# Order of three kinds of tiles written out, and sums placed by a count of the lead of TensorE over VectorE

**Profiler page.** How to read it: one execution, slowest core, us unless ns; L and a number is a source line. 1 busy time by engine, 2 the same in 40 slices (tenths; PEclk the granted TensorE clock), 3 DMA queues, 4 the chain that set the end, 5 groups by cost and what they waited for, 6 DMA issues and landing times.

```text
span 860.4 us, 38584 instructions
## 1 busy us (share of the span) xinstructions
PE 850.4 (99%) x15208; PEld 282.7 (33%) x15208; DVE 822.2 (96%) x731; ACT 751.0 (87%) x5264; POOL 794.8 (92%) x342
## 2 busy tenths in 40 slices
PE   8999999999999999999999999999999999999997
PEld 3333333334333333333233333333333333333332
DVE  7999999999999999999899999999999999999996
ACT  2999999998489999999758999999966999998995
POOL 5999999989999999999999989898999999989996
PEclk9999999999999999999999999999999999999999
DMA  9854564569555557557936655645994666544612
GB/s 346 310 197 148 180 223 166 188 235 329 204 182 197 174 165 239 180 170 246 344 131 207 214 189 171 231 136 168 314 306 147 196 201 213 186 161 160 223 62 94
DMA packets 69734, 174.99 MB, mean 203 GB/s; under 512 B 12849, under 2 KB 13105, under 8 KB 69553
## 3 DMA queue, kind: packets, MB, share of 16 engines
q1 hardware_dynamic: 69264, 172.00, 58.6%
q10 hardware_dynamic: 288, 0.52, 0.2%
HBM read 126.62 MB, written 45.88 MB: 200 GB/s over the span
## 4 chain that ended last, share of the span: by engine, by line
PE 96%; DVE 1%; POOL 1%; issue 1%; POOLq 0%; ACT 0%; DVEq 0%
PE ps L270 61%; PE ps L308 18%; PE ps L282 16%; POOL low L405 1%; DVE low L360 1%; DVE high L360 1%; PE ps L318 0%; POOLq L164 0%; DVE bprod L360 0%; ACT o_blk L420 0%; DVE zeros L342 0%; DVEq L359 0%
## 5 line engine op out<-in xcount | busy, mean ns | idle before, releaser
L405 POOL TENSOR_TENSOR low<-low,high 128x1024 f32<-128x1024 f32 x280 | 661.5, 2386 | 59.2 <-DVE high L360 59.0
L431 ACT ACTIVATE bprod<-bprod 128x64 f32<-128x64 f32 x2560 | 612.8, 248 | 0.0
L270 PE MATMUL ps<-moving,wT 64*32 64x512 f32 x9920 | 587.1, 591 | 2.3 <-DMA wT<-w 0.8
L431 ACT ACTIVATION_READ_ACCUMULATOR bprod<-bprod 128x1 f32 x2560 | 498.7, 195 | 0.0
L360 DVE TENSOR_TENSOR low<-ps,mult 128x1024 f32<-128x1024 f32 x280 | 339.8, 1214 | 18.0 <-PE ps L270 18.0
L360 DVE TENSOR_TENSOR high<-ps,mult 128x1024 f32<-128x1024 f32 x280 | 339.6, 1213 | 5.7 <-PE ps L270 5.7
L270 PEld LDWEIGHTS ps<-moving,wT 64*32 64x32 f32 x9920 | 185.7, 106 | 360.6 <-issue 210.9
L360 DVE TENSOR_TENSOR bprod<-ps,x_nat 128x1024 f32<-128x1024 f32 x160 | 194.2, 1214 | 6.8 <-PE ps L282 6.7
L282 PE MATMUL ps<-wB,moving 64*32 64x512 f32 x2560 | 173.1, 591 | 0.3
L308 PE MATMUL ps<-low,pick 64*32 64x512 f32 x2720 | 166.4, 593 | 2.2 <-POOL low L405 0.8
L420 ACT ACTIVATE o_blk<-ps 128x1024 f32<-128x1024 f32 x85 | 86.9, 1023 | 77.4 <-PE ps L308 76.9
(11 more groups left out here) (6 smaller groups left out, 0.6 us busy)
## 6 DMA issues: line engine op xcount, KB each, us to landing
out<-o_blk SPq DMA_DIRECT2D x85, 512.0 KB, 5.2
wT<-w SPq DMA_DIRECT2D x123, 320.0 KB, 5.3
xo<-xd SPq DMA_DIRECT2D x60, 512.0 KB, 6.2
moving<-xv SPq DMA_DIRECT2D x79, 256.0 KB, 6.6
mult<-xm SPq DMA_DIRECT2D x35, 512.0 KB, 7.0
wB<-wb SPq DMA_DIRECT2D x40, 256.0 KB, 2.9
x_nat<-xn SPq DMA_DIRECT2D x16, 256.0 KB, 6.4
out_b<-b_out SPq DMA_DIRECT2D x40, 32.0 KB, 3.7
```

The costliest lines, as they stand in the source:

```text
L270: mm = pe.matmul(ps_slot(v)[c:c + 32, u, :], wT[rows, g % WSLOTS, col:col + 32], moving_of(ch, pairs[u])[rows, :], start=True, stop=True)
L405: pool.tensor_tensor(low_of(j), low_of(j), high[:, FOLDS[j] % HIGH, :, :], ALU.add).then_inc(fold_ready, 1)
L431: act.activation(products, products, ACT.Copy, accum_out=b_out[:, n % 2, b, e:e + 1]).then_inc(reduced, 1)
```

**Old kernel.**

- median of 3 runs: 862.56 us (862.48 to 863.67)
- the profiled execution, time: 862.32 us
- its span in the profile: 860.4 us
- busy: TensorE (PE): 850.4 us, 99%
- busy: VectorE (DVE): 822.2 us, 96%
- busy: GpSimd (POOL): 794.8 us, 92%
- busy: ScalarE (ACT): 751.0 us, 87%
- DMA, mean: 203 GB/s
- chain that ended last: PE 96%, DVE 1%, POOL 1%

**Computes.**

```python
n = inputs.shape[1]                       # 40; inputs (2048, 40, 64), param (64, 780, 64), float32
rowidx, colidx = _pair_indices(n)         # all pairs i < j
p = inputs[:, rowidx]
q = inputs[:, colidx]
out = jnp.einsum('bie,fie,bif->bi', p, param, q)
return out[:, None, :]
```

**Patch.** The order of the tiles in a quarter is now a string with one letter for each tile (F fold, b batch, o own); within a kind the order is as before. The sums of a group are no longer placed at a fixed lag. A counter goes along the slots: each slot that VectorE multiplies adds 4 and each slot takes off 3, with a floor of -1; sums take off 7. The sums of a group come at the first slot that is at least 7 slots behind its last tile with the counter at 6 or above, and 13 slots behind it at the latest. All operations, their sizes and the buffers are the same.

```diff
-LAG = 10
+LAG = 7
+LATEST = 13
+AHEAD = 6
+LEAST = -1
...
+KINDS = ("FFFbFFbbFFoFbFFbboFFbFFobFbFFbFFFbobFFFbFobFbFFbFFbFobFFbFboFFFbb"
+         "FoFbFFbFbFFobFFbbFboFFFFbobFFFbFFbFbobFFFFbobFFFFbFFFFbFbFoo")
...
 def chunk_tiles():
...
-    end = own[-2:]
-    slots = 2 * len(fold) + len(batch) + len(own)
-    due = [(6 + (slots - 16) * i / len(batch), tile) for i, tile in enumerate(batch)]
-    due += [(10 + (slots - 20) * i / len(own[:-2]), tile) for i, tile in enumerate(own[:-2])]
-    due.sort(key=lambda d: d[0])
-    out, at = [], 0
-    while fold or due:
-        if due and (not fold or at >= due[0][0]):
-            out.append(due.pop(0)[1])
-        else:
-            out.append(fold.pop(0))
-        at += 2 if out[-1][0] == "fold" else 1
-    return out + end
+    tiles = {"F": iter(fold), "b": iter(batch), "o": iter(own)}
+    return [next(tiles[kind]) for kind in KINDS]
...
 def pe_order():

-    out, g = [], 0
+
+    out, g, lead = [], 0, 0
     for v in range(FIRST_SLOT[-1]):
         out.append(("slot", v))
-        if g < NGROUPS and v >= LAST_SLOT[SUMMED[g * TILES + TILES - 1]] + LAG:
-            out.append(("sums", g))
-            g += 1
+        lead = max(lead + (0 if v in SPILLED_SLOTS else 4) - 3, LEAST)
+        if g < NGROUPS:
+            behind = v - LAST_SLOT[SUMMED[g * TILES + TILES - 1]]
+            if behind >= LAG and lead >= AHEAD or behind >= LATEST:
+                out.append(("sums", g))
+                lead = max(lead - 7, LEAST)
+                g += 1
     return out + [("sums", h) for h in range(g, NGROUPS)]
```

**Effect.** Run time went down by 2.4%.

The kernel after takes 842.05 us (median; 840.63 to 843.96) against 862.52 us before (862.37 to 863.67). The ratio is 0.9761, 95% interval 0.9743 to 0.9779: 20.5 us less, against 13 us in the forecast.

The account below looks back on a forecast made before the run. VectorE and TensorE were taken to share the limit, losing time by turns, with VectorE waiting about 30 us for TensorE. Taking 13 us of these off 862.6 us gave 849.6 us, range 839 to 861.

Parts of the forecast that it names:

- What bounds the kernel: Whole kernel: VectorE (products about 816 us) and TensorE (about 817 us) lose time by turns; uninterrupted VectorE would need about 830 us.
- the 14 us at the two ends: VectorE's time besides its 722 products of about 816 us, counted into the 830 us of an uninterrupted VectorE.
- TensorE's busy share says nothing of it: TensorE counts as busy for 850.4 us, but that does not mean that it works at its own pace.
- Where the waits stand: At sums: TensorE gives 1.7 us to work feeding VectorE nothing while too few slots lie ready; one stop is 1.94 us.
- What the two parts do: Sums are delayed or advanced until slots lie ready, and own tiles are spread; most of the 30 us should go.
- the step on the string: In the tile order: spreading own tiles, which give VectorE nothing, helps remove its waits; no separate size given.
- The size: VectorE's waits for TensorE: 13 us taken off 30 us, from 862.6 to 849.6 us.
- What stays: Forced placements after 13 slots, and the start of a quarter behind two own tiles, keep some of the 30 us.
- The way to the other side: If 40 of 85 sums wait 0.2 us or more for GpSimd and VectorE starves as before: about 870 us; slower 0.12.

**Why the prediction was right, and where its size was off.**

The kernel became faster because VectorE no longer runs dry where TensorE's sums stand close to own slots, neither of which feeds it. Its waits for TensorE fell from 30.4 to 12.8 us, 17.6 of the 18.2 us between the two profiled spans; with the same order of tiles and the same mean lag, but 41 of the 85 sums put right behind own slots, the kernel took 876.63 us instead of 842.05.

- **What bounds the kernel** (two engines of nearly equal need, about 816 and 817 us, losing time by turns, so that an uninterrupted VectorE would give about 830 us): right for VectorE. In all five kernels measured the span less VectorE's waits is 829.4 to 830.1 us, while the spans go from 842.2 to 874.8 us. TensorE's 817 us stay an estimate from its pace; no run shows TensorE alone. That the 830 us held so closely is in part luck. The wait of 4.8 us for the first slot was counted twice, in the 30 us of waits and in the 14 us at the two ends (6.6 us before VectorE's first product, 6.7 us behind its last). On the other side VectorE's starts after its first product lost 30.5 us before, 4.9 us more than the 25.6 us of waits there, and the two make up for each other.
- **TensorE's busy share says nothing of it**: right. TensorE counted as busy for 99% of the span in each of the five kernels. The Trainium skill, "Perfetto Trace Analysis", section "Identifying the Most-Contended Engine", calls matmul busy time a poor measure of how close a kernel is to roofline, because matmuls are pipelined, and points to the matmul work done against the peak and to the busy share of the weight loads. The traces agree on matmul busy time. The share of the weight loads in the profile rose as the time fell (32% in the slowest of the five kernels, 33% before, 39% after), but not as a measure of work: each kernel has the same 15,208 loads, whose durations add up to 1,615 to 1,617 us, more than the span. The profile counts overlapping loads once, and counted so they went from 275.7 us in the slowest to 324.7 us after.
- **Where the waits stand** (at sums, where 1.7 us feed VectorE nothing): right, and narrower than it was put. Sums with no own slot near are mostly carried by the slots that lie ready: after, VectorE works through 1.72 us of sums without a stop. Before, 46 of VectorE's products started 0.08 us or more behind the usual pace of 1.13 us, 29.3 us in all. Of 65 products with both sums and an own slot within the four positions ahead in TensorE's order, 31 were late, by 24.0 us; of 239 with sums alone, 13 were, by 4.7 us. The stop of 1.94 us that the forecast laid to sums had two own slots directly ahead of these sums.
- **What the two parts do** (the counter moves the sums to where slots lie ready, and the string spreads own tiles): the step on the string failed. The string with sums at a fixed lag of 10 slots took 865.93 us, 0.3% more than before, so as a spreading of own tiles it is worth nothing by itself. The counter with the old order took 855.56 us, about 7.5 us less than the 863.07 us of the kernel before measured beside it. Both together take off 20.5 us, far more than the two singly. The counter keeps sums away from an own slot that has just passed, but does not look ahead; in the old order an own slot followed directly on 11 of its sums, and VectorE stopped at all 11. With the new order and the fixed lag one still followed directly on 10 sums; with order and counter together none does.
- **The size** (13 us off, of 30 us of waits): the term was too small, and smaller than the forecast's own words, that most of the 30 us should go. 17.6 us of the waits went. The stock was also mis-sized the other way: 4.8 us of the 30 were the wait for the very first slot, which no order of later work can touch, so 17.6 of 25.6 us went, about seven tenths, where 13 of 30 were taken off. The timed medians differ by 20.5 us, more than the 18.4 us between the profiled executions, since the profiled one of the kernel after was the slowest of its runs.
- **What stays** (the start of a quarter, and sums forced at 13 slots): right in part. 5.0 of the remaining 8.0 us lie at the three starts of a quarter, but only 2.3 us of them right behind two own slots in a row. The other 2.7 us came some 9 us later, behind sums that took 2.0 to 2.3 us instead of 1.72 us. These sums were not among those only 7 slots behind their tiles (8, 9 and 12), and why they took longer stays open. What the forced sums cost was not measured apart.
- **The way to the other side** (sums only 7 slots behind wait for GpSimd's folds): it did not come. TensorE waited 0.9 us for GpSimd in the whole kernel after, against 0.8 us before. The mean lag stayed at 10.0 slots: the shortest lags were balanced by longer ones.

**What to carry to other kernels.**

Where one engine feeds another through a short ring, and some of its work feeds that other engine nothing, the order of such work counts beside its amount (about 34 us here between two places of the same sums): keep two such pieces apart, and let the slots that lie ready pay for each one singly. A rule that places one piece by what has already passed needs an order that keeps the next few positions clear (or must look ahead, which was not tried here); try the two parts singly before giving either the gain. To read the stock for such a change, take the waits of the fed engine, less the one for its first input; the feeding engine's busy share can stay at 99% throughout.

**What the runs showed of the hardware.**

VectorE's products are longer in the records than their pace: 1.21 to 1.22 us each, but one starts every 1.13 us, so two in a row overlap in the records by about 0.08 us. At a stop this overlap is missing, and the stop costs about 0.08 us more than the wait that the trace shows: ahead of 316.43 us, in the kernel with sums beside own slots, the wait is 0.81 us, and the start is 2.02 us behind the one before it, 0.89 us over the pace.
